# Cross-attention block on Trainium2: the keys of groups 3 to 8 as three float32r products of context and key weights in two parts each

**Profiler page.** The page is one execution under the profiler, slowest core; times in us unless marked ns, Lnnn a source line. Parts: engine busy times, 40 slices in busy tenths (PEclk is TensorE's granted clock), DMA queues, the critical chain, the costliest instruction groups (busy, mean ns, idle before and its releaser), DMA issues.

```text
span 199.5 us, 3896 instructions; the slowest of 8 cores (196.1 to 199.5 us)
## 1 busy us (share of the span) xinstructions
PE 187.3 (94%) x1394; PEld 154.0 (77%) x1394; DVE 124.2 (62%) x225; ACT 124.0 (62%) x329; POOL 81.4 (41%) x110
## 2 busy tenths in 40 slices
PE   7659999999999999999999999999987999999993
PEld 6215767978799898988979889898874777788880
DVE  0050674578986299989898986668864446423321
ACT  2022844489999638757656969897968635643440
POOL 1040024334143042241719877794572940433321
PEclk9996999999999999999999999999999999999999
DMA  3898999995192049049009224107211000000101
GB/s 88 205 306 238 292 305 328 295 298 199 31 359 88 0 108 364 1 99 377 6 23 373 80 85 163 38 7 239 65 55 36 0 0 0 3 2 3 56 0 53
DMA packets 14051, 26.27 MB, mean 132 GB/s; under 512 B 1552, under 2 KB 8208, under 8 KB 13008
## 3 DMA queue, kind: packets, MB, share of 16 engines
q1 hardware_dynamic: 13792, 25.50, 39.4%
q10 hardware_dynamic: 144, 0.26, 0.5%
q0 software_dynamic: 96, 0.26, 0.4%
HBM read 24.24 MB, written 0.52 MB: 124 GB/s over the span
## 4 chain that ended last, share of the span: by engine, by line
PE 81%; ACT 5%; DMA 5%; DVE 3%; issue 2%; SPq 1%; POOL 1%; POOLq 0%; DVEq 0%; ACTq 0%
PE ps L810 23%; PE ps L854 21%; PE ps L935 8%; PE ps L799 7%; PE ps L821 5%; PE ps L788 5%; DMA m_gu<-in_wqkv 5%; PE ps L946 4%; PE ps L843 4%; PE ps L831 2%; ACT by_sin L483 2%; ACT m_gu L467 1%; PE ps L864 1%; DVE by_cos L580 1%; DVE wq_lo L613 1%
## 5 line engine op out<-in xcount | busy, mean ns | idle before, releaser
L364 POOL TENSOR_TENSOR q_rot<-by_cos,by_sin 128x512 f32<-128x512 f32 x16 | 22.3, 1393 | 32.2 <-DVE by_sin L584 32.2
L483 ACT ACTIVATE by_sin<-ps 64x512 f32<-64x512 f32 x32 | 19.0, 592 | 12.3 <-PE ps L810 12.0
L935 PEld LDWEIGHTS ps<-c_t,m_gu 128*128 128x128 f16 x352 | 21.2, 98 | 5.1 <-ACT by_cos L555 0.6
L375 POOL TENSOR_SCALAR m_gu<-tern,signs 128x176 f16<-128x176 f16 x32 | 24.6, 788 | 0.0
L447 ACT ACTIVATE probs<-ps,neg_max 128x64 f32<-128x64 f32 x64 | 19.3, 317 | 8.0 <-DVE neg_max L608 8.0
L369 POOL TENSOR_TENSOR probs<-probs,row_inv 128x256 f32<-128x256 f32 x16 | 9.8, 612 | 34.6 <-DVE row_inv L625 34.6
L854 PE MATMUL ps<-wo_hi,o_hi 128*128 128x512 f32 x56 | 23.7, 422 | 0.0
L935 PE MATMUL ps<-c_t,m_gu 128*128 128x128 f16 x352 | 22.9, 219 | 0.3 <-ACT by_cos L555 0.3
L810 PE MATMUL ps<-xr_hi,wq_hi 128*128 128x256 f32 x128 | 22.0, 294 | 0.8 <-DVE by_cos L580 0.8
L854 PE MATMUL ps<-wo_hi,o_lo 128*128 128x512 f32 x56 | 22.0, 394 | 0.0
L589 DVE TENSOR_TENSOR wq_lo<-raw,wq_hi 128x1024 fp32r<-128x1024 f32 x16 | 21.4, 1336 | 0.9 <-ACT wq_hi L477 0.8
(11 more groups left out here) (113 smaller groups left out, 374.1 us busy)
## 6 DMA issues: line engine op xcount, KB each, us to landing
raw<-in_wqkv SPq DMA_DIRECT2D x7, 1280.0 KB, 9.4
wo<-in_wo SPq DMA_DIRECT2D x8, 1024.0 KB, 6.3
m_gu<-in_wqkv SPq DMA_DIRECT2D x8, 256.0 KB, 8.7
raw<-in_wqkv SPq DMA_DIRECT2D x2, 512.0 KB, 7.9
h_hi<-in_w_gu SPq DMA_DIRECT2D x1, 704.0 KB, 14.4
h_lo<-in_w_gu SPq DMA_DIRECT2D x1, 704.0 KB, 16.5
raw<-tern_d SPq DMA_DIRECT2D x32, 22.0 KB, 2.0
acc<-in_x SPq DMA_DIRECT2D x1, 512.0 KB, 9.2
```

What stands on the lines that cost most here:

```text
L364: pool.tensor_tensor(q_rot[n % Q_BUFS][:, :, :, :].rearrange("p b h q -> p h b q"), by_sequence(by_cos[n % 2][:, :, :]), by_sequence(by_si ...
L375: pool.tensor_scalar(m_gu[:, w, kt, :, k, :], tern[w][:, (2 * kt) ^ k, :, :], signs[:, kt * OCT + k:kt * OCT + k + 1], 1.0, ALU.mult, ALU. ...
L483: ins = act.activation(by_sin[n % 2][b:b + 64], q_ps[a:a + 64], ACT.Copy, scale=Q_SCALE)
L935: ins = pe.matmul(gu_ps[m % GU_RING][w], m_gu[:, w, k, c, :, :].rearrange("p a d -> p (a d)"), part[:, k, at], start=(k == 0 and part is x ...
```

**Timings so far.**

- time, median of 3 (range): 199.96 us (199.6 to 200.04)
- profiled execution, its time: 201.31 us
- its span on the slowest core (others 196.1 to 198.2): 199.5 us
- busy in the span: PE, PEld, DVE, ACT, POOL: 187.3, 154.0, 124.2, 124.0, 81.4 us
- busy in 55 to 70 us: PE, DVE, ACT, POOL: 15.00, 9.11, 12.58, 3.86 us
- busy in 115 to 130 us: PE, DVE, ACT, POOL: 15.00, 10.52, 12.28, 11.52 us
- chain that ended last: PE, and of it the keys (L799): 81%, 7%
- granted TensorE clock in 55 to 145 us: 1.00

**Reference program.**

```python
q = (query @ Wq).reshape(nb, q_len, H, D).transpose(0, 2, 1, 3)
k = (key @ Wk).reshape(nb, q_len, KVH, D).transpose(0, 2, 1, 3)     # key = value = context, Wk 512 x 1024
v = (value @ Wv).reshape(nb, q_len, KVH, D).transpose(0, 2, 1, 3)
q = q * cos + _rotate_half(q) * sin
k = k * cos + _rotate_half(k) * sin
k = jnp.repeat(k, GROUPS, axis=1)
v = jnp.repeat(v, GROUPS, axis=1)
scores = jnp.einsum('bhqd,bhkd->bhqk', q, k) / jnp.sqrt(jnp.float32(D))
scores = jnp.where(mask == 0, jnp.float32(-1000000000.0), scores)
attn = jax.nn.softmax(scores, axis=-1)
x = jnp.einsum('bhqk,bhkd->bhqd', attn, v)
return x.transpose(0, 2, 1, 3).reshape(nb, q_len, H * D) @ Wo
...
x = x + xattn(layernorm(x), ctx, ctx, pos, mask, Wq, Wk, Wv, Wo)
x = x + ffn(layernorm(x), w_gate, w_up, w_down)
```

**Patch.** For g = 2 to 7, ScalarE copies the group's key weights to `k_hi` (float32r, 128x512) at the end of odd steps, and GpSimd subtracts it from the raw weights, in place (`raw_lo` lies on `raw`), after its sum of the queries in the same step. The context is split once, in step 0: `c_hi` by ScalarE, `c_lo` by GpSimd (128x1024 each). TensorE then waits for `c_lo` and the group's `raw_lo` and issues 12 float32r matmuls into the same PSUM bank in place of 4 float32 ones. g = 0 and 1 stay as they were. `c_hi`, `k_hi` and `raw_lo` take the places of `normed`, `rope_rows` and `raw` (a `handed_on` tensor's place goes to the next one made); `c_lo` has a place of its own.

```diff
@@ -47,6 +47,7 @@
 SPLIT_BUFS = 2
+FIRST_SPLIT = 2
 O_BUFS = 6
@@ -113,11 +114,18 @@
+        def handed_on(name, shape, dt):
+
+            with nc.sbuf_tensor(name, shape, dt) as t:
+                return t
+
         ident, ones = sb("ident", [P, P], F32), sb("ones", [P, P], F32)
...
         acc = sb("acc", [P, TILES, EMB], F32)
-        normed = sb("normed", [P, TILES, EMB], F32)
+        normed = handed_on("normed", [P, TILES, EMB], F32)
+        c_hi = sb("c_hi", [P, KT, TOK], F32R)
+        c_lo = sb("c_lo", [P, KT, TOK], F32R)
         stats, mean_var = sb("stats", [P, 2 * TILES, 6], F32), sb("mean_var", [P, 2 * TILES, 2], F32)
@@ -128,13 +136,17 @@
         pos_wrap = sb("pos_wrap", [P, TILES], I32)
-        rope_rows = sb("rope_rows", [P, TILES, 2 * HEAD_DIM], F32)
+        rope_rows = handed_on("rope_rows", [P, TILES, 2 * HEAD_DIM], F32)
+        k_hi = sb("k_hi", [P, KT, HEAD_DIM], F32R)
         cos_t, sin_t, sin_swapped = (sb(t, [P, TOK], F32) for t in ("cos_t", "sin_t", "sin_swapped"))
...
-        raw = [sb(f"raw{i}", [P, KT, RAW_COLS], F32) for i in range(RAW_BUFS)]
+        raw, raw_lo = [], []
+        for i in range(RAW_BUFS):
+            raw.append(handed_on(f"raw{i}", [P, KT, RAW_COLS], F32))
+            raw_lo.append(sb(f"raw_lo{i}", [P, KT, RAW_COLS], F32R))
         wo_sb = [sb(f"wo{i}", [P, GROUP, EMB], F32) for i in range(WO_BUFS)]
@@ -209,6 +221,8 @@
         pred_ready = sem("pred_ready")
+        c_hi_ready, c_lo_ready = sem("c_hi_ready"), sem("c_lo_ready")
+        k_hi_ready, k_lo_ready = sem("k_hi_ready"), sem("k_lo_ready")
         var_ready, std_ready, normed_ready = sem("var_ready"), sem("std_ready"), sem("normed_ready")
@@ -290,6 +304,10 @@
             return raw[g % RAW_BUFS][:, :, at:at + 2 * HEAD_DIM]
+
+        def key_weights(g):
+
+            return raw[g % RAW_BUFS][:, :, 0:HEAD_DIM]
@@ -364,6 +382,15 @@
+            def context_lo():
+                pool.wait_ge(c_hi_ready, 1)
+                pool.tensor_tensor(c_lo[:, :, :], c_t[:, :, :], c_hi[:, :, :].bitcast(F32), ALU.subtract).then_inc(c_lo_ready, 1)
+
+            def key_weight_lo(g):
+                pool.wait_ge(k_hi_ready, g - FIRST_SPLIT + 1)
+                pool.tensor_tensor(raw_lo[g % RAW_BUFS][:, :, 0:HEAD_DIM], key_weights(g), k_hi[:, :, :].bitcast(F32),
+                                   ALU.subtract).then_inc(k_lo_ready, 1)
+
             def normalize(n):
@@ -408,6 +435,10 @@
                         sum_k(n // 2 + 1)
+                if n == 0:
+                    context_lo()
+                if n % 2 == 1 and n // 2 + 2 < KV_HEADS:
+                    key_weight_lo(n // 2 + 2)
                 expand_some(expanded, EXPANDS_IN.get(n, 0))
@@ -452,6 +483,11 @@
                 act.activation(by_parity(o_hi[o_at(n)]), pv_out, ACT.Copy).then_inc(o_hi_ready, 1)
+
+            def key_weight_hi(g):
+                act.wait_ge(raw_in[g % RAW_BUFS], 16 * (g // RAW_BUFS + 1))
+                act.wait_ge(k_done, g)
+                act.activation(k_hi[:, :, :], key_weights(g), ACT.Copy).then_inc(k_hi_ready, 1)
@@ -520,6 +556,10 @@
                     weight_hi(n + 4)
+                if n == 0:
+                    act.activation(c_hi[:, :, :], c_t[:, :, :], ACT.Copy).then_inc(c_hi_ready, 1)
+                if n % 2 == 1 and n // 2 + 2 < KV_HEADS:
+                    key_weight_hi(n // 2 + 2)
                 if n < LAST - 1:
@@ -795,8 +835,16 @@
                     pe.wait_ge(k_mul, g)
-                for k in range(KT):
-                    ins = pe.matmul(k_ps[:, 0, :], raw[g % RAW_BUFS][:, k, 0:HEAD_DIM], c_t[:, k, :], start=(k == 0), stop=(k == KT - 1))
+                if g < FIRST_SPLIT:
+                    for k in range(KT):
+                        ins = pe.matmul(k_ps[:, 0, :], key_weights(g)[:, k, :], c_t[:, k, :], start=(k == 0), stop=(k == KT - 1))
+                else:
+                    pe.wait_ge(c_lo_ready, 1)
+                    pe.wait_ge(k_lo_ready, g - FIRST_SPLIT + 1)
+                    k_lo = raw_lo[g % RAW_BUFS][:, :, 0:HEAD_DIM]
+                    steps = [(a, b, k) for a, b in ((k_hi, c_hi), (k_hi, c_lo), (k_lo, c_hi)) for k in range(KT)]
+                    for s, (a, b, k) in enumerate(steps):
+                        ins = pe.matmul(k_ps[:, 0, :], a[:, k, :], b[:, k, :], start=(s == 0), stop=(s == len(steps) - 1))
                 ins.then_inc(k_done, 1)
```

**Forecast.** TensorE was taken to bound the kernel where the change acts; 199.96 - 1.8 (shorter key matmuls) + 0.6 (waits) = 198.8 us, range 197.7 to 200.2 us.

**After the run.** The kernel needs nearly the same time, 0.50% more.

The changed kernel takes 201.25 us (median of 22 runs), the kernel before 200.09 us in the same runs: a ratio of 1.0050, 95% interval 1.0027 to 1.0073. It is slower by about 1 us, where 1.2 us less had been forecast. In some runs the cores of one die have a lower granted clock and the run takes longer; the ratios leave out the runs that are clearly slowed by it, and the steps of the experiments are read on the four cores at or near the full clock. Groups are named here as in the title, one above g: group 3 is g = 2, whose keys are made in loop step 2, group 5 is g = 4, in step 6, and group 7 is g = 6, in step 10.

What follows compares the result with a forecast made beforehand.

Steps and rivals of the forecast that it cites:

- TensorE bounds the stretch, and twelve float32r matmuls are shorter than four float32 ones, by 0.3 us a group: Key matmuls of six groups: TensorE busy 15.00 of 15 us at 55 to 70 us; 1.8 us saved in all.
- ScalarE's copies lie beside TensorE: Half of a 1.05 us weight copy per group, about 1.05 us once for the context, mostly hidden beside TensorE.
- At group 5 the subtraction ends 0.2 to 0.3 us after TensorE wants it: At g = 4, GpSimd has the rest part at 83.07 us, keys' weights load at 82.91; 0.3 us allowed.
- 0.3 us is enough for every other wait: Another 0.3 us allowed for ScalarE's full stretch before 70 us and for GpSimd behind its expansions.
- The subtraction was priced at 1.29 us on GpSimd and nothing on VectorE: Each group's 128x512 GpSimd subtraction was priced as the sum of the queries, 1.29 us; no VectorE cost was named.
- The strongest way to the other side: Late GpSimd subtractions and probability scaling: 2.4 + 1.0 us of waits against 1.8 us gain, about 201.3 us; slower 0.13.

**Why the prediction was wrong.**

The kernel went from 200.09 to 201.25 us, where 198.8 us had been forecast. The main cause of the slowdown is that GpSimd's subtractions for the key weights, on which TensorE waits, come late at two of the six groups. The loop step that makes the keys of group 3 (g = 2) went from 9.66 to 10.84 us and that of group 7 (g = 6) from 9.23 to 10.36 us, which outweighs what the other four steps save. With those six subtractions left out (the keys' matmuls then read the `hi` part in place of the rest part), everything else kept, the two steps took 9.69 and 8.86 us and the kernel ran at 0.9885 of the time before (0.9810 to 0.9960).

- **TensorE bounds the stretch, and twelve float32r matmuls are shorter than four float32 ones, by 0.3 us a group.** Right, and a little low: groups measured 0.36 to 0.37 us, 2.1 us over six in a run that had ScalarE's copies but no subtractions, against a forecast of 1.8 us.
- **ScalarE's copies lie beside TensorE.** Right: with the copies alone the kernel took 0.9882 of the time before, no worse than with no splitting at all (0.9901), whose intervals overlap.
- **At group 5 the subtraction ends 0.2 to 0.3 us after TensorE wants it.** Right: the keys of g = 4 started 4.25 us after the step's scores in place of 4.00, and the step took 9.14 us, 0.25 us over the 8.89 us that it took with ScalarE's copies and no subtractions.
- **0.3 us is enough for every other wait.** This is the step that failed. Against the run with copies alone, the subtractions cost 10.84 - 9.34 = 1.5 us at group 3, 0.25 at group 5 and 10.36 - 8.86 = 1.5 us at group 7: 3.2 us, where 0.6 us had been allowed in all. The estimate worked out the margin in one step of GpSimd's queue, group 5's, and gave all the others one lump. Group 3's step could have been laid out in the same way from the trace before: the queries' sum took 2.15 us and ended 4.40 us after the scores, the keys were due 4.44 us after them, and a subtraction of 1.26 us has no room in 0.04 us. With only the context's subtraction left out, the step still took 10.66 us. Group 7's step would have passed the same check: before the change its queries' sum ended 112.85 + 1.29 - 112.31 = 1.83 us after the scores and its keys started 4.00 us after them, 2.2 us of room for a subtraction of 1.29 us. What took that room is the next point.
- **The subtraction was priced at 1.29 us on GpSimd and nothing on VectorE.** A second miss, in the price. It took 1.26 to 1.29 us in five groups and 2.27 us at group 7, where a subtraction of VectorE was already running; and VectorE's own subtraction for the query weights took up to 2.33 us beside it, its mean rising from 1.34 to 1.59 us. About two loop steps before group 7's keys are due, that delay of 1.0 us reached GpSimd through the input of its queries' sum, and TensorE itself came 0.4 us sooner by the shorter keys: by the timelines, GpSimd's five weight expansions began 3.4 in place of 1.8 us after the scores ahead of them, took 5.38 in place of 4.96 us, and left the scaling of the probabilities 2.1 us later. TensorE, whose transposes had about 1.1 us to spare, waited 0.9 us for it and then 0.5 us for the keys.
- **The strongest way to the other side: GpSimd's subtractions 0.4 us late in most groups, and the scaling of the probabilities as late in the four last.** Its kind was right, since both came late. That its sum, 201.3 us, is close to the measured 201.25 us is luck: in the run two groups had 1.5 us each, one 0.25 us and three none, and the late scaling held TensorE at two groups, not at four.

That the stalls come of the place in GpSimd's queue is settled for both by runs that kept all of the new work. With the context and group 3's weights split one loop step and more earlier, group 3's step fell to 9.31 us and no other key step changed. With three of the five expansions moved from step 8 to step 13, group 7's step fell to 8.86 us. The kernels took 201.76 and 201.26 us, beside 202.29 us of the kernel before in the same runs. So it is the place in GpSimd's queue, and not the amount of work, that made the kernel slower: GpSimd is busy for 47% of the changed kernel's span. The two moves were not tried together.

**What to carry to other kernels.**

A helper engine that is idle more than half of the time can still be late: when work is added to its queue, lay out each loop step in which the work will stand, from the input that releases its predecessor to the moment the consumer starts, and take the smallest margin, not one example. A margin read from the trace before is not enough where the new work delays another engine: at group 7 it was 2.2 us for an instruction of 1.29 us, and all of it was used up. Look at the steps where the helper has other batches of work (here the first steps and the weight expansions), since whatever stands behind the new instruction is pushed too. A saving of 0.37 us six times is undone by two such misses; here, moving the first of the new work a loop step ahead took one of them away at no cost elsewhere.

**What the hardware showed that was not expected.**

VectorE and GpSimd hold each other up when both subtract two tensors in SBUF, and by the lengths they work one after the other and not side by side: the one that begins second takes about 1 us longer. In the changed kernel GpSimd's subtraction ran from 97.89 to 99.18 us; VectorE's, begun at 97.94, took 2.33 us and so ended 1.09 us after GpSimd's, where it took 1.35 us before the change. From 114.40 us on they took turns: VectorE's until 116.07, GpSimd's, 2.27 us long, until 117.22, VectorE's next, 2.30 us long, until 118.30, each ending 1.1 to 1.2 us after the one that held it. The Trainium skill, page "SBUF — State Buffer", section "Who interferes with whom", says that a VectorE instruction with two SBUF inputs contends with a GpSimd instruction that reads SBUF; this trace agrees, by those lengths. The same page of the Trainium skill, "SBUF — State Buffer", under "SBUF: two separate sides", calls it an exclusive lock for the whole instruction; the 1.15 and 1.08 us that the held ones needed after their holders' ends bear that out. The contention also reaches work that was already there: VectorE's busy time rose by 4.6 us with not one instruction more.
